# An audio tower on one core: local scores in three column groups, one edge product per batch, and another order around the second pair's last chunk

## The diff under test

The nine score columns of a batch take 32 columns instead of 64 (`VW`), and each window position becomes three products of 252 columns (`PAIR`, two tiles) on three groups of 32 output columns instead of two products of 378. The tile order in the rows changes with that. The tail weights of all tiles of a batch are made by an instruction of their own (`aw_next`), turned in one transpose instead of five, and multiplied in one product with a block-diagonal matrix `xE`, which GpSimd builds from 45 rows of x that eight new transfers bring. Tanh goes by single window positions throughout, the filler products (`stay_warm`) are spread out, and batch 0's rows, keys and queries stand ahead of the last chunk of pair two; the second pair's softmax stands behind the first attention tile on VectorE.

```diff
--- before.py
+++ after.py
@@ -34,6 +34,9 @@
 GROUPS_T = P // WIN + 1
 EXT = ZW + P
 TALL = 72
+VW = 32
+PAIR = 2 * P
+NX = (NT - 1) * WIN
 GT = 3
 NG = B * NT // GT
 QE = E // 2
...
@@ -119,9 +122,13 @@
         mx = sb("mx", [P, 2, 2 * NT])
         es = sb("es", [P, 2, 2 * NT, WIN])
         rs = sb("rs", [P, 2, 2 * NT])
-        aw = sb("aw", [P, 2 * NT, GROUPS_T * WIN])
+        aw = sb("aw", [P, 2 * NT, P])
         awT = sb("awT", [P, 2, NT, P])
-        awE = sb("awE", [P, 2, NT - 1, P])
+        awE = sb("awE", [P, 2, P])
+        aw_next = sb("aw_next", [P, 2, NT * WIN])
+        x_next = sb("x_next", [NX, B, C])
+        xE = sb("xE", [P, B, NT, C])
+        own = sb("own", [NX, 2, NT // 2])
         h0 = sb("h0", [P, B, NT, C])
 
 
...
@@ -293,6 +298,13 @@
             sp.dma_start(table_ext.ap()[LEAD:LEAD + TABLE], rtable).then_inc(ext_out, 16)
             rest = EXT - LEAD - TABLE
             sp.dma_start(table_ext.ap()[LEAD + TABLE:EXT], rtable[0:rest]).then_inc(ext_out, 16)
+            for b in range(B):
+                for first, row, n in ((1, 0, 3), (2, 3, 2)):
+                    sp.dma_start(x_next[WIN * row:WIN * (row + n), b, :],
+                                 bass.AP(xrow.tensor, (b * L + first * P) * C, [[PAIR * C, n], [C, WIN], [1, C]])
+                                 ).then_inc(xnext_in, 16)
+            sp.dma_start(scalec[:, :], bass.AP(scale.tensor, 0, [[0, 128], [1, 1]])).then_inc(foldw_in, 16)
+            sp.dma_start(projb[:, 0, :], bass.AP(proj_b.tensor, 0, [[0, P], [1, C]])).then_inc(foldw_in, 16)
             for dst, src, n in ((g2b, ln2_g, C), (b2b, ln2_b, C), (gateb, gate_b, E)):
                 sp.dma_start(dst[:, 0, :], bass.AP(src.tensor, 0, [[0, P], [1, n]])).then_inc(ffnw_in, 16)
             sp.wait_ge(ext_out, 48)
@@ -363,6 +375,24 @@
                 nc.gpsimd.memset(rank[:, e:e + 1], float(E - e))
             nc.gpsimd.memset(half_neg[:, :], -0.5).then_inc(const_set, 1)
             pool.wait_ge(const_set, 1)
+            nc.gpsimd.memset(xE[:, :, :, :], 0.0).then_inc(mask_step, 1)
+            nc.gpsimd.memset(own[:, :, :], 1.0).then_inc(mask_step, 1)
+            pool.wait_ge(mask_step, 5)
+            for odd in range(2):
+                row0 = odd * WIN * (NT // 2)
+                t = own[:, odd, :]
+                nc.gpsimd.affine_select(out=t, in_=t, compare_op=ALU.is_ge, fill=0.0, base=-row0,
+                                        pattern=[[-WIN, NT // 2]], channel_multiplier=1).then_inc(mask_step, 1)
+                pool.wait_ge(mask_step, 6 + 2 * odd)
+                nc.gpsimd.affine_select(out=t, in_=t, compare_op=ALU.is_ge, fill=0.0, base=row0 + WIN - 1,
+                                        pattern=[[WIN, NT // 2]], channel_multiplier=-1).then_inc(mask_step, 1)
+                pool.wait_ge(mask_step, 7 + 2 * odd)
+            pool.wait_ge(xnext_in, 2 * B * 16)
+            for b in range(B):
+                nc.gpsimd.tensor_tensor(xE[0:NX, b, :, :].rearrange("p (m k) c -> p m k c", k=2),
+                                        x_next[:, b, :].unsqueeze(1).unsqueeze(2).to_broadcast([NX, NT // 2, 2, C]),
+                                        own[:, :, :].rearrange("p k m -> p m k").unsqueeze(3)
+                                        .to_broadcast([NX, NT // 2, 2, C]), ALU.mult).then_inc(xE_set, 1)
 
             def first_power(g, w):
 
...
@@ -513,7 +543,7 @@
 
             def window_softmax(j):
 
-                f = ps[0:P, 4, 0:NT * C].rearrange("p (u m) -> p u m", m=C)[:, :, 0:2 * WIN]\
+                f = ps[0:P, 4, 0:NT * VW].rearrange("p (u m) -> p u m", m=VW)[:, :, 0:2 * WIN]\
                     .rearrange("p u (b r) -> p u b r", b=2)
                 m = mx[:, j, :].rearrange("p (u b) -> p u b", b=2)
                 dve.wait_ge(fT_mm, j + 1)
@@ -528,11 +558,15 @@
                 if b == 0:
                     dve.wait_ge(const_set, 1)
                 at_least(dve, awT_mm, b - 1)
+                e = es[:, j, :, :].rearrange("p (u b) r -> p b u r", b=2)[:, h, :, :]
+                groups = P // WIN
                 nc.vector.tensor_tensor(
                     aw[:, :, :].rearrange("p (u b) (g r) -> p b u g r", b=2, r=WIN)[:, h, :, :, :],
-                    es[:, j, :, :].rearrange("p (u b) r -> p b u r", b=2)[:, h, :, :].unsqueeze(2)
-                    .to_broadcast([P, NT, GROUPS_T, WIN]),
-                    band[:, :, :].unsqueeze(1).to_broadcast([P, NT, GROUPS_T, WIN]), ALU.mult).then_inc(aw_done, 1)
+                    e.unsqueeze(2).to_broadcast([P, NT, groups, WIN]),
+                    band[:, 0:groups, :].unsqueeze(1).to_broadcast([P, NT, groups, WIN]), ALU.mult)
+                nc.vector.tensor_tensor(
+                    aw_next[EDGE:P, h, :].rearrange("p (u r) -> p u r", r=WIN), e[EDGE:P],
+                    band[EDGE:P, groups, :].unsqueeze(1).to_broadcast([NE, NT, WIN]), ALU.mult).then_inc(aw_done, 1)
 
             def window_sums(j):
                 nc.vector.tensor_reduce(mx[:, j, :], es[:, j, :, :], AX.X, ALU.add).then_inc(smax_chain, 1)
...
@@ -612,6 +646,7 @@
 
             def queries_out(b):
                 dve.wait_ge(q_mm, b + 1)
+                dve.wait_ge(prep_dve, 5)
                 nc.vector.tensor_scalar(cols(qS[b]), halves((0, 6)[b]), qkc[:, 0:1], None, ALU.add).then_inc(q_out, 1)
 
             def half_split(u):
@@ -635,27 +670,21 @@
             add_chunk(1)
             add_chunk(2)
             add_chunk(3)
-            add_chunk(4, 0)
             window_softmax(0)
-            add_chunk(4, 1)
             window_weights(0)
             window_sums(0)
             window_weights(1)
             nc.vector.memset(pr[:, :, NW:NP], 0.0).then_inc(edge_set, 1)
-            add_chunk(4, 2)
-            add_chunk(5, 0, 1)
+            add_chunk(4)
             first_rows(0)
             first_moments(0, 1)
-            add_chunk(5, 2)
+            add_chunk(5, 0)
             weights()
             first_normalize()
             weights_out()
+            add_chunk(5, 1, 2)
+            queries_out(0)
             first_rows(1)
-            window_softmax(1)
-            window_weights(2)
-            window_sums(1)
-            queries_out(0)
-            window_weights(3)
             dve.wait_ge(hankel_in, 16)
 
             def scores(n):
@@ -765,6 +794,10 @@
                                             ALU.mult).then_inc(cw_done, 1)
 
             scores(0)
+            window_softmax(1)
+            window_weights(2)
+            window_sums(1)
+            window_weights(3)
             first_moments(1, 1)
             scores(1)
             first_rows(2)
@@ -854,9 +887,9 @@
                                      bias=tokb[:, 0:1]).then_inc(q_ev, 1)
 
             def tanhs(k, lo=0, hi=RC):
-                for r0, r1 in ((0, RC),) if k < WHOLE else ((r, r + 1) for r in range(lo, hi)):
-                    act.wait_ge(sum_dve, RC * k + r1)
-                    t = ts[:, k % TS, r0:r1, :]
+                for r in range(lo, hi):
+                    act.wait_ge(sum_dve, RC * k + r + 1)
+                    t = ts[:, k % TS, r, :]
                     nc.scalar.activation(t, t, ACT.Tanh).then_inc(tanh_w, 1)
 
             def window_exp(j):
@@ -867,7 +900,7 @@
 
                 act.wait_ge(f_mm, (j + 1) * (WIN // RC))
                 at_least(act, fT_mm, j)
-                nc.scalar.activation(frow[:, :], ps[:, 2 * j, 0:HALF], ACT.Copy).then_inc(f_copied, 1)
+                nc.scalar.activation(frow[0:3 * VW, 0:PAIR], ps[0:3 * VW, 2 * j, 0:PAIR], ACT.Copy).then_inc(f_copied, 1)
 
             keys(0)
             queries()
@@ -878,10 +911,7 @@
                 at_least(act, tok_mm, b - 1)
                 t, n = UP[b], b % 2
                 nc.scalar.activation(awT[:, n, :, :].rearrange("p (h i) n -> p h (i n)", h=2), halves(t, P), ACT.Copy)
-                nc.scalar.activation(awE[0:TAIL, n, 0:4, EDGE:P], ps[0:TAIL, t, HALF:HALF + 4 * NE]
-                                     .rearrange("p (i n) -> p i n", n=NE), ACT.Copy)
-                nc.scalar.activation(awE[0:TAIL, n, 4, EDGE:P], ps[0:TAIL, t + 1, HALF:HALF + NE],
-                                     ACT.Copy).then_inc(awT_ev, 1)
+                nc.scalar.activation(awE[0:NX, n, EDGE:P], ps[0:NX, t, HALF:HALF + NE], ACT.Copy).then_inc(awT_ev, 1)
 
             def rows_out(b):
                 act.wait_ge(hT_mm, b + 1)
@@ -907,22 +937,24 @@
 
             tanhs(0)
             tanhs(1)
+            tanhs(2)
+            scores_out(0)
+            tanhs(3, 0, 1)
+            window_exp(0)
+            tanhs(3, 1, 3)
+            weights_up(0)
+            weights_up(1)
             act.wait_ge(prep_mm, 3)
             nc.scalar.activation(wvt[:, :], ps[0:C, 3, 64:64 + C], ACT.Copy).then_inc(prep_act, 1)
-            tanhs(2)
-            scores_out(0)
-            tanhs(3, 0, 2)
-            window_exp(0)
-            tanhs(3, 2, 3)
-            weights_up(0)
-            weights_up(1)
             tanhs(4)
```

(72 more changed lines are left out.)

## The computation

```python
# local attention: WIN = 9, n_w = 742 windows for each sequence
x_win = x[:, idx]                       # idx = arange(n_w)[:, None] + arange(9)
key = einsum('nwsc,cu->nwsu', x_win, W_key)
qry = einsum('nwc,cu->nwu', x[:, 4:4 + n_w], W_qry)
score = einsum('nwsu,u->nws', tanh(qry[:, :, None, :] + key + b), v)
weight = softmax(score, axis=2)
h = einsum('nwsc,nws->nwc', x_win, weight)

# full attention on the normalised rows
n = layernorm(layernorm(h), ln1_g, ln1_b)
q, k, v = split(n @ qkv_w + qkv_b)
p = softmax(q @ k.T + rel_bias) * scale
h = h + layernorm((p @ v) @ proj_w + proj_b, ln2_g, ln2_b)

# experts on the normalised rows: top two of eight, exact gelu
h = h + sum_e cw[:, e] * (gelu(n3 @ W1[e] + b1[e]) @ W2[e] + b2[e])
```

## Baseline

| what | before |
|---|---|
| time, median of three runs | 213.84 us (212.36 to 214.07) |
| time of the profiled execution | 213.98 us |
| its span in the trace | 212.1 us |
| TensorE (PE) busy | 189.9 us, 90% |
| TensorE weight loads (PEld) busy | 104.2 us, 49% |
| VectorE (DVE) busy | 129.5 us, 61% |
| ScalarE (ACT) busy | 119.9 us, 57% |
| GpSimd (POOL) busy | 63.3 us, 30% |
| chain that ended last, by engine | PE 75%, DVE 13%, ACT 4%, issue 4%, POOL 1% |

### One profiled run, no edit

One profiled execution on the slowest core, in us unless ns is written; L12 is line 12 of the kernel. 1 busy time (PEld: TensorE's weight loads), 2 busy tenths in 40 slices (PEclk: granted clock), 3 DMA queues, 4 the chain that ended last, 5 costly groups with the idle time before them and its releaser, 6 DMA issues.

```text
span 212.1 us, 3338 instructions
## 1 busy us (share of the span) xinstructions
PE 189.9 (90%) x1087; PEld 104.2 (49%) x1087; DVE 129.5 (61%) x392; ACT 119.9 (57%) x236; POOL 63.3 (30%) x84
## 2 busy tenths in 40 slices
PE   6989899699969999999999499999769999999961
PEld 6544385487736646464565165345214544443410
DVE  4299778666683646576556944873982385533451
ACT  0378583455475776575765553574934587465620
POOL 3000004024079400720070207039622315234531
PEclk9999999999999999999999888899997999999997
DMA  4234156000000000000000077019200194177101
GB/s 116 60 74 81 17 156 126 0 3 2 0 3 0 0 3 0 3 0 3 0 0 2 5 152 143 2 41 217 39 3 0 40 208 88 40 156 138 36 3 36
DMA packets 17027, 10.58 MB, mean 50 GB/s; under 512 B 11380, under 2 KB 16628, under 8 KB 17010
## 3 DMA queue, kind: packets, MB, share of 16 engines
q1 hardware_dynamic: 16530, 10.34, 23.0%
q10 hardware_dynamic: 480, 0.03, 0.2%
HBM read 9.51 MB, written 0.86 MB: 49 GB/s over the span
## 4 chain that ended last, share of the span: by engine, by line
PE 75%; DVE 13%; ACT 4%; issue 4%; POOL 1%; POOLq 0%; DVEq 0%; ACTq 0%
PE ps L1314 14%; PE ps L1322 9%; PE ps L1239 9%; PE ps L1212 8%; PE ps L1224 7%; PE ps L1044 5%; PE ps L1009 3%; PE ps L1096 3%; DVE ts L669 3%; PE ps L1273 2%; PE ps L1099 2%; PE ps L1155 2%; PE ps L1178 2%; PE ps L1330 2%; PE ps L1265 1%
## 5 line engine op out<-in xcount | busy, mean ns | idle before, releaser
L990 ACT ACTIVATE ts<-ps,b1s 128x378 f32<-128x378 f32 x64 | 33.1, 577 | 27.9 <-PE ps L1314 27.7
L669 DVE CUSTOM_DVE_ANT_0 ts<-ps,hankel 126x742 f32<-126x742 f32 x24 | 22.3, 930 | 25.3 <-PE ps L1212 25.2
L1314 PE MATMUL ps<-nS,w1s 64*128 64x378 f32 x128 | 36.4, 535 | 0.0
L935 ACT ACTIVATE xT<-ts,nmax 126x742 f32<-126x742 f32 x24 | 21.8, 910 | 13.9 <-DVE nmax L669 13.7
L1322 PE MATMUL ps<-ts,w2s 128*64 128x378 f32 x128 | 24.9, 502 | 3.4 <-DVE kbuf L804 2.2
L1224 PE MATMUL ps<-ident,xT 126*126 126x126 f32 x144 | 20.7, 282 | 2.4 <-ACT pT L943 2.4
L943 ACT ACTIVATE pT<-ps 126x378 f32<-126x378 f32 x48 | 20.6, 479 | 3.7 <-PE ps L1224 3.5
L1314 PEld LDWEIGHTS ps<-nS,w1s 64*128 64x128 f32 x128 | 14.7, 194 | 15.4 <-issue 6.2
L1239 PE MATMUL ps<-pT,vals 126*64 126x378 f32 x96 | 21.1, 560 | 1.1 <-DVE vals L610 1.1
L1212 PE MATMUL ps<-kS,qk 64*126 64x372 f32 x96 | 21.7, 523 | 0.3
L1224 PEld LDWEIGHTS ps<-ident,xT 126*126 126x126 f32 x144 | 16.0, 143 | 11.9 <-ACT xT L935 6.6
(11 more groups left out here) (170 smaller groups left out, 303.1 us busy)
## 6 DMA issues: line engine op xcount, KB each, us to landing
gb<-gate_rows SPq DMA_DIRECT2D x8, 378.0 KB, 6.0
qk<-gate_rows SPq DMA_DIRECT2D x8, 378.0 KB, 6.2
xT<-in_x_columns SPq DMA_DIRECT2D x2, 375.0 KB, 3.6
hankel<-table_ext SPq DMA_DIRECT2D x1, 675.3 KB
xr<-in_x SPq DMA_DIRECT2D x4, 157.5 KB
out<-h SPq DMA_DIRECT2D x4, 157.5 KB
w1s<-in_L_ffn_W SPq DMA_DIRECT2D x2, 256.0 KB
w2s<-in_L_ffn_W SPq DMA_DIRECT2D x1, 256.0 KB
```

The lines of the kernel that those rows point to most:

```text
L669: nc.vector.tensor_tensor_reduce(out=sc[:, i % 2, :].rearrange("p (h m) -> p h m", h=2), in0=s, in1=bias, scale=-1.0, scalar=BIG, op0=ALU. ...
L935: nc.scalar.activation(pr[:, i % 2, 0:NW], sc[:, i % 2, :], ACT.Exp, bias=nmax[:, i % 2:i % 2 + 1], scale=-1.0, accum_out=rsum[:, i:i + 1] ...
L990: nc.scalar.activation(ge[:, k % RG, :], ps[:, k % 4, 0:HALF], ACT.Gelu, bias=b1s[:, k % E:k % E + 1]).then_inc(gelu_done, 1)
L1314: mm(ps[:, k % 4, 0:HALF], w1s[rows, e, :], nS[rows, b, HALF * hf:HALF * hf + HALF], start=True, stop=True).then_inc(up_mm, 1)
```

## A guess before measuring

TensorE and VectorE hand the path to each other around the change. The early 2.4 us are given back by reordering, batch 3's shorter averages return 0.5 us, the loop is unchanged: plus 0.6 us, 214.4 us, range 211.4 to 217.2.

## On the chip

Slower: a run takes 3.0% more time than it did.

The changed kernel is slower: the ratio to the kernel before is 1.0295, with a 95% interval from 1.0245 to 1.0345. Its four runs are 218.81, 219.87, 225.95 and 226.26 us, against 213.28 us (median of four, 212.36 to 214.07). Every ratio here leaves out executions that took over 1.5% longer than the fastest of their kernel: of the changed kernel's these are the two longer ones, the profiled one of 225.95 us among them, with a mean granted clock of 0.90 against 0.928 and 0.946 in the shorter two, and why they differ was not tried.

The account below looks back on a forecast made before the run.

Parts of the forecast that it names:

- The products: TensorE's local scores at 0.44 instead of 0.66 us per position, one 0.56 us edge product per batch; some 6 us less work.
- Batch 0's averages: After the first pair's scores and tanh, predicted about 2.4 us before their 30.71 us; the reordering gives this back.
- The chain behind the first tile: Second pair's softmax follows the first attention tile on VectorE: first near 42 us, second near 49.8, fourth about 56.5.
- The forecast's four terms: Between first and second attention tile: softmax with weights and sums 3.7 us, transposes 0.9, averages 1.9, weight products 0.5.
- The clock: Granted clock, nine tenths or more before, could fall in new TensorE gaps; held only by the range's upper end, 217.2 us.
- the likeliest case: Whole kernel at 214.4 us, plus 0.6 us; chance 0.47 for a time within 1% of before.
- The strongest way to the other side: Second pair's chain overlaps better than counted, so the early 2.4 us survive: 211.4 us; faster by over 1% had chance 0.25.

## Looking back

### Why the prediction was wrong

**The main cause.** The new order of work around the first attention tile made the kernel slower; the new products made it faster. With the new products and the old order the kernel took 211.27 us (ratio to before 0.9863); with the old products and the new order, 221.98 us (1.0395). Each half of the order was enough by itself: with the new products and only batch 0's rows, keys and queries ahead of the second pair's last chunk the kernel took 219.91 us, with only the pair's softmax behind the first tile 220.76 us. The order costs in two ways. It leaves TensorE idle for 2.9 us ahead of batch 0's rows and for 3.2 us behind the first attention scores (a third stretch of 1.0 us or more, the wait for the new rows of x, comes with the new products in either order); behind such stretches the granted clock falls to half, and the products that follow take nearly twice as long. And it puts the second pair's softmax, transposes and averages in series between the first and the second attention tile. Filler products in all three stretches, nothing else changed, held the clock at 1.00 to 70 us and gave 216.02 us (1.0153).

The traces show how much each part costs. Behind the fourth tile the kernels differ by up to 1.8 us, and their clocks differ there too, so what counts is the stretch from VectorE's first addition to its fourth attention tile:

| kernel as traced | first addition, fourth tile (us) | between | behind |
|---|---|---|---|
| before | 10.29, 55.83 | 45.5 us | 156.3 us |
| new products, old order | 10.00, 54.21 | 44.2 us | 155.1 us |
| changed, fillers in all three stretches | 9.27, 57.71 | 48.4 us | 156.4 us |
| changed (execution of 225.95 us) | 8.84, 67.85 | 59.0 us | 156.3 us |
| changed, softmax ahead of the first tile | 9.10, 61.68 | 52.6 us | 156.3 us |
| the same with fillers | 9.44, 56.13 | 46.7 us | 154.6 us |

So the products won 1.3 us, the order at full clock cost 4.2 us, and the half clock cost another 10.6 us in the changed kernel's traced execution and 5.9 us in the kernel with the softmax ahead. The changed kernel's executions of 218.81 and 219.87 us, from which its ratio comes, have no trace; by the ratios the 2.95 points are -1.4 for the products, 2.9 for the order at full clock and 1.4 for the clock, the last two uncertain by about one point each.

**The products: right in direction, with less gain.** The forecast was 0.44 us for a position of the local scores and 0.56 us for the one edge product, some 6 us of TensorE work, little of it on the path. Measured were 0.49 us for a position, and 0.69 us from the start of batch 1's edge product to that of the next product (29.35 to 30.04 us), which makes some 4.7 us. Three column groups side by side pay, if not in full: three products of 252 columns take less time than two of 378, 0.49 against 0.66 us for the same 756 columns. The Trainium skill (TensorEngine Tiling (Array Packing), Theoretical Speedup) gives column tiles of 32 up to four times the rate, and 64 up to twice. The trace agrees in direction, with three groups of 32 in use. Batch 0's averages came 2.4 us earlier, as forecast, but by luck: 1.4 us of that was there before the first addition, so the products brought 1.0 us. Of the 1.4 us that they fell short, 1.0 us is the edge product's wait for the new rows of x, which the averages stood behind.

**The wait for the new rows of x: left out of the sum.** The forecast gave the eight new transfers no price. The trace after has them issued one after the other from 17.68 to 23.46 us, 0.63 to 0.78 us each; they had landed at 26.4 us, GpSimd finished batch 0's block near 27.4 us, and the edge product waited 1.00 us, 1.0 to 1.9 us in the five other traces that had it without fillers ahead. What this wait alone costs was not tried.

**The chain behind the first tile: the right mechanism, sized too small.** The forecast was that the second tile, at 49.8 us, would come later than before in spite of an earlier first tile at 42, and the fourth near 56.5. With the clock held they came at 41.74, 50.94 and 57.71 us. The first is a hit by luck, since this execution began its first addition 1.0 us earlier than the one that the forecast was counted from; from that addition on, all three came late, by 0.8, 2.2 and 2.2 us. From the first to the second tile the forecast had 7.8 us and 9.20 were measured. The forecast's four terms, softmax with weights, transposes, averages and weight products, make 7.0 us and took 7.45; the first tile's own pass over VectorE (0.85 us) and the second tile's scores (0.90 us) are not among them. From the second to the fourth it had 6.7 us, and 6.77 were measured. Putting the softmax back ahead of the first tile, with the clock held in both kernels, gave 212.81 instead of 216.02 us, and 1.7 of the 4.2 us up to the fourth tile. The other 2.5 us go with batch 0's keys ahead of the last chunk: the second pair's softmax then begins later (41.01 us with fillers, against 37.60 with the old order), and the fourth tile came at 56.13 us against 54.21.

**The clock: the step that failed.** The prediction named a fall of the granted clock in the new idle stretches of TensorE, put it into the upper end of its range, 217.2 us, and gave it no term in the sum: the likeliest case, 214.4 us, stands at full clock, because the page before shows nearly that there. But its own times held one of the idle stretches: the first scores are done when the first tile reaches VectorE near 42 us, and the next work for TensorE, the second pair's transposes, needs the tile's pass, the softmax and the first weights ahead of it. For the other, ahead of batch 0's rows, it gave no time. On the timeline of TensorE before, no idle stretch from 33 to 46 us is longer than 0.9 us, so full clock there said nothing about a kernel with 3 us stretches. The range left 2.8 us for the clock. With the clock held the kernel's 216.02 us lie inside the range, the short chain included; the fall took it out, to 218.81 us and more. How much it costs is best seen in the kernel with batch 0's keys ahead of the last chunk and the softmax ahead of the first tile: 219.91 us as it stands, 212.81 us with eight filler products. The Trainium skill (TensorE: Matmul & The Clock Gate, HAM oscillation — how this bites in real kernels) describes this: waits between bursts of products throttle the clock, and the next burst starts slow. The traces agree in this, with the clock at 0.50 behind waits of 1.93 and 3.18 us.

**The strongest way to the other side** was that the second pair's chain overlaps better and 2.4 us survive, 211.4 us. Nothing of that was seen with the new order. The old order with the new products, 211.27 us, is where such a time lies.

What stays open: which of the idle stretches the clock falls behind, and when it comes back. The fillers themselves delayed nothing that the trace shows: from the first addition to batch 0's averages it is 19.43 us with them and 19.45 without, to batch 0's rows 25.57 us in both, and the last filler ended 0.44 us ahead of the second pair's transposes.

### What to carry to other kernels

Work that is taken off TensorE, or moved so that it waits for another engine, has to be followed by the question what TensorE does in the meantime: stretches of 1.2 to 3.2 us without products were followed here by up to 24 us at half clock, which cost more than the products saved. List the idle stretches of the new order from the same sum that gives the new time, and compare them with the longest one that the kernel before has at full clock. To tell clock from order, fill the stretches, all of them, with products that nobody reads: one run shows what is left.

### What the runs showed of the hardware

The half clock lasted although TensorE was busy without a break: with the old products and the new order from 48 to 70 us, busy for 22.00 of 22 us at a granted clock of 0.50; in the changed kernel's traced execution from 46 to 69 us, all but 0.6 us of it, with a busy share of 1.00 in the last 11 us; and in the kernel with the softmax ahead of the first tile from about 46.6 to 57 us. After the first fall of the changed kernel's traced execution the clock was back after 3.4 us (35.7 to 39.1 us). Most falls came after the idle stretch: idle until 34.41, half clock from about 35.7; idle until 45.38, when products began again, half clock from 46.0. One came within a stretch: with only the softmax moved behind the first tile, TensorE was idle until 41.72 us and the clock at half from 41.6.

Idle stretches of like length were not always followed by a fall: with the old order TensorE was idle for 1.00 and 1.50 us between 27 and 34 us and the clock stayed at 1.00, while 1.44 us in one kernel and 1.93 us in another were followed by half clock; where only the softmax was moved, the same two stretches passed at 1.00, and the clock fell in a later one of 1.20 us. Fillers in the later stretches alone did not help against a fall behind the first.
